# Adjacency residual-norm layer: another operator order at start and end, and column sums of four weight tiles formed by VectorE

## What was changed

Batch 0 forms its operator as later batches do (rows scaled, transposed, copied), by single graphs, with ten warming matmul pairs ahead of it in place of four. Denominators are guarded and inverted in halves. The products w2 times gamma of tiles 0 to 3 are summed by VectorE into one tile, which is split and added to the column sums by two matmuls in the projection of graph 1; tiles 4 to 7 stay with TensorE. At the end the variance's epsilon is put into the statistics of the first half, the last matmul stands two terms later, and the last graph is normalised and stored in two halves, the second by ScalarE's queue. The diff, cut to its core:

```diff
+                    sp.dma_start(out[NB - 1, :, g], t_sb[:, g]).then_inc(stored, 16)
                 else:
                     sp.wait_ge(end_ready, 1)
-                sp.dma_start(out[NB - 1, :, g], t_sb[:, g]).then_inc(stored, 16)
-            sp.wait_ge(stored, 16 * (NB - 1 + GB))
+                    sp.dma_start(out[NB - 1, :, g, :DI // 2], t_sb[:, g, :DI // 2]).then_inc(stored, 16)
+            sp.wait_ge(stored, 16 * (NB + GB))
...
                 for half, ready in enumerate((beht_first_ready, beht_last_ready)):
-                    pe.wait_ge(ready, b + 1)
+                    if b > 0 or half == 1:
+                        pe.wait_ge(ready, b + 1)
                     for i in range(HALF):
                         g = half * HALF + i
+                        if b == 0 and half == 0:
+                            pe.wait_ge((beht_graph_ready, ready)[i], 1)
                         last = pe.matmul(s_and_d[half][:, i], ht_sb[:, g], beht_w[:, g], start=True, stop=True)
                     last.then_inc(s_done, 1)
...
-                    pe.wait_ge(ready, b)
+                    pe.wait_ge(ready, b + 1)
...
             def add_column_sums(ht):
-                if ht == 0:
+                if ht < GAMMA_TILES:
+                    return
+                if ht == GAMMA_TILES:
                     pe.wait_ge(ones_r_ready, 1)
-                pe.matmul(p_agg[:], ones_r[:], w2h[:, ht], start=ht == 0, stop=False)
-                last = pe.matmul(p_agg[:], ones_r[:], w2l[:, ht], start=False, stop=ht == HT - 1)
-                if ht == HT - 1:
-                    last.then_inc(colsum_done, 1)
+                pe.matmul(p_agg[:], ones_r[:], w2h[:, ht], start=ht == GAMMA_TILES, stop=False)
+                pe.matmul(p_agg[:], ones_r[:], w2l[:, ht], start=False, stop=False)
+
+            def add_part_sum():
+
+                pe.wait_ge(sum_high_ready, 1)
+                pe.matmul(p_agg[:], ones_r[:], sum_high[0], start=False, stop=False)
+                pe.wait_ge(sum_low_ready, 1)
+                pe.matmul(p_agg[:], ones_r[:], sum_low[0], start=False, stop=True).then_inc(colsum_done, 1)
...
+                if (i, ht) == PART_AT and first:
+                    add_part_sum()
...
-                if i == GB and ht == 3:
+                if i == GB and ht == LAST_HALF_AT:
                     aggregate_y(b, of_batch[GB - 1])
...
-            keep_warm(4)
-            first_d_columns()
-            first_operator()
+            keep_warm(10)
+            operator(0)
             keep_warm(2)
+            pe.wait_ge(ident_ready, 1)
+            transpose_operator(0)
+            keep_warm(0)
             first_hidden()
...
-            copy_d_rows()
+            copy_gt(0)
...
+                        if ht == 6:
+                            act.wait_ge(gamma_steps, GAMMA_TILES)
+                            act.activation(sum_high[0], gamma_sum, ACT.Copy).then_inc(sum_high_ready, 1)
...
+            act.wait_ge(end_ready, 2)
+            act.dma_start(out[NB - 1, :, GB - 1, DI // 2:], t_sb[:, GB - 1, DI // 2:]).then_inc(stored, 16)
...
+            def first_edge_scales():
+
+                def compared(g):
+                    dve.tensor_scalar(ht_sb[:, g], adjt_sb[:, g], 0.0, 0.0, ALU.not_equal, ALU.add,
+                                      accum_out=deg[:, g:g + 1]).then_inc(ht_ready, 1)
+
+                def guarded(half):
+                    dve.wait_ge(ht_ready, HALF * (half + 1))
+                    dve.tensor_scalar(degs[:, halves[half]], deg[:, halves[half]], 1.0, None, ALU.max)\
+                       .then_inc(be_steps, 1)
+
+                def inverted(half):
+                    dve.wait_ge(be_steps, (1, 3)[half])
+                    dve.reciprocal(be[:, halves[half]], degs[:, halves[half]]).then_inc(be_steps, 1)
+
+                def edges_scaled(g):
+                    return dve.tensor_scalar(beht_w[:, g, :P], ht_sb[:, g], be[:, g:g + 1], None, ALU.mult)
+
+                dve.wait_ge(adj_loaded, 16)
+                dve.tensor_copy(beht_w[:, :, P], adjt_sb[:, :, 0]).then_inc(w_ready, 1)
+                compared(0)
+                compared(1)
+                compared(2)
+                guarded(0)
+                compared(3)
+                inverted(0)
+                guarded(1)
+                dve.wait_ge(be_steps, 2)
+                edges_scaled(0).then_inc(beht_graph_ready, 1)
+                inverted(1)
+                edges_scaled(1).then_inc(beht_first_ready, 1)
...
+            def first_operator():
+
+                def denominators(half):
+                    graphs = halves[half]
+                    dve.wait_ge(s_done, half + 1)
+                    dve.tensor_scalar(dsafe[:, graphs], s_and_d[half][:, :, P], TINY, None, ALU.max)\
+                       .then_inc(d_steps, 1)
+                    dve.tensor_scalar(above[:, graphs], s_and_d[half][:, :, P], 0.0, None, ALU.is_gt)\
+                       .then_inc(d_steps, 1)
+                    dve.tensor_copy(counts[:, graphs], s_and_d[half][:, :, P + 1]).then_inc(d_steps, 1)
+
+                def inverse(half):
+                    graphs = halves[half]
+                    dve.wait_ge(d_steps, 4 * half + 1)
+                    dve.reciprocal(dinv[:, graphs], dsafe[:, graphs]).then_inc(d_steps, 1)
+
+                def scaled(g):
+                    half = g // HALF
+                    return dve.tensor_scalar(g_sb[:, g], s_and_d[half][:, g % HALF, :P], dinv[:, g:g + 1],
+                                             above[:, g:g + 1], ALU.mult, ALU.mult)
+
+                denominators(0)
+                inverse(0)
+                dve.wait_ge(d_steps, 4)
+                scaled(0)
+                denominators(1)
+                scaled(1).then_inc(g_first_ready, 1)
+                inverse(1)
+                dve.wait_ge(d_steps, 8)
+                scaled(2)
+                scaled(3).then_inc(g_last_ready, 1)
+                dve.tensor_tensor(drec, dinv, above, ALU.mult).then_inc(d_steps, 1)
+                dve.wait_ge(d_steps, DREC_STEPS)
+                dve.tensor_tensor(g_sums[:, 0], counts, drec, ALU.mult).then_inc(d_steps, 1)
...
+                n = D_STEPS * b
...
-                    dve.wait_ge(d_steps, n + 3 * half + 1)
-                    dve.reciprocal(drec[:, graphs], dsafe[:, graphs]).then_inc(d_steps, 1)
-                dve.wait_ge(d_steps, n + 6)
-                dve.tensor_tensor(drec, drec, above, ALU.mult).then_inc(d_steps, 1)
-                if b > 1:
-
-                    dve.wait_ge(gt_done, 2 * (b - 1))
-                dve.wait_ge(d_steps, n + 7)
-                for half, graphs in enumerate(halves):
-                    dve.tensor_tensor(g_sums[:, b % 2, graphs], s_and_d[half][:, :, P + 1], drec[:, graphs], ALU.mult)\
-                       .then_inc(d_steps, 1)
-                for g in range(HALF):
-                    last = dve.tensor_scalar(g_sb[:, g], s_and_d[0][:, g, :P], drec[:, g:g + 1], None, ALU.mult)
-                last.then_inc(g_first_ready, 1)
+                    dve.tensor_copy(counts[:, graphs], count).then_inc(d_steps, 1)
+                    dve.wait_ge(d_steps, n + 4 * half + 1)
+                    dve.reciprocal(dinv[:, graphs], dsafe[:, graphs]).then_inc(d_steps, 1)
+                if b > 0:
+
+                    dve.wait_ge(gt_done, 2 * b)
+                dve.wait_ge(d_steps, n + 4)
+                dve.tensor_scalar(g_sb[:, 0], s_and_d[0][:, 0, :P], dinv[:, 0:1], above[:, 0:1], ALU.mult, ALU.mult)
+                dve.wait_ge(d_steps, n + 8)
+                dve.tensor_tensor(drec, dinv, above, ALU.mult).then_inc(d_steps, 1)
+                dve.tensor_scalar(g_sb[:, 1], s_and_d[0][:, 1, :P], dinv[:, 1:2], above[:, 1:2], ALU.mult, ALU.mult)\
+                   .then_inc(g_first_ready, 1)
+                dve.wait_ge(d_steps, n + DREC_STEPS)
+                dve.tensor_tensor(g_sums[:, b % 2], counts, drec, ALU.mult).then_inc(d_steps, 1)
...
+            def add_gamma(ht):
+                dve.wait_ge(w2_loaded[ht // (HT // 2)], 16)
+                if ht == 0:
+                    dve.tensor_scalar(gamma_sum, w2_stage[ht], gammac[:, ht:ht + 1], None, ALU.mult)\
+                       .then_inc(gamma_steps, 1)
+                else:
+                    dve.wait_ge(gamma_steps, ht)
+                    dve.scalar_tensor_tensor(gamma_sum, w2_stage[ht], gammac[:, ht:ht + 1], gamma_sum,
+                                             ALU.mult, ALU.add).then_inc(gamma_steps, 1)
...
+            def guard_variance(piece):
+
+                dve.wait_ge(bns_ready, piece.n + 1)
+                dve.tensor_scalar(bns[:, piece.g, 2:3], bns[:, piece.g, 2:3], EPS * DI, None, ALU.add)\
+                   .then_inc(guarded, 1)
...
+            first_edge_scales()
             first_operator()
-            first_operator_sums()
...
+            add_gamma(0)
+            add_gamma(1)
...
+                        if 0 < ht < 3:
```

(114 more changed lines are left out.)

## What the kernel has to compute

```python
H = (adj != 0); w = adj[:, 0, :]                      # 128 graphs, 128 x 128
Dn = H @ w;  Dn = where(Dn > 0, 1 / Dn, 0)
Be = H.sum(axis=1);  Be = where(Be > 0, 1 / Be, 0)
conv(x, W, b) = Dn * (H @ (Be * (H.T @ (x @ W.T)))) + b
h = relu(conv(x, W1, b1))                             # x: 128 x 512, W1: 1024 x 512
h = layer_norm(h) * gamma + beta
y = conv(h, W2, b2) + x                               # W2: 512 x 1024
out = layer_norm(x + y)                               # no scale, no shift
```

## The kernel as it stood

| | |
|---|---|
| Time, median of 3 runs | 232.38 us (232.37 to 232.79) |
| The profiled execution's own time; its span | 232.45 us; 230.9 us |
| TensorE matmul busy | 219.4 us (95%) |
| VectorE busy | 174.5 us (76%) |
| ScalarE busy | 111.6 us (48%) |
| GpSimd busy | 23.9 us (10%) |
| Share of TensorE in the chain that ended last | 87% |
| Granted TensorE clock, mean of the core | 0.992 |

### One profiled run, no edit

One profiled execution on the slowest core, in us unless ns is written; L12 is line 12 of the kernel. 1 busy time (PEld: TensorE's weight loads), 2 busy tenths in 40 slices (PEclk: granted clock), 3 DMA queues, 4 the chain that ended last, 5 costly groups with the idle time before them and its releaser, 6 DMA issues.

```text
span 230.9 us, 3905 instructions; the slowest of 8 cores (229.2 to 230.9 us)
## 1 busy us (share of the span) xinstructions
PE 219.4 (95%) x1067; PEld 184.9 (80%) x1067; DVE 174.5 (76%) x395; ACT 111.6 (48%) x185; POOL 23.9 (10%) x42
## 2 busy tenths in 40 slices
PE   4999999999999999999999999999999999999960
PEld 3988888888888888888888888888888888888840
DVE  4276999897999689948757699948667688856881
ACT  2356979621425796812134796712125797302140
POOL 1000000000111230001022130001022230010221
PEclk9999999999999999999999999999999999999996
DMA  6999314100000008300400003000000012000017
GB/s 121 289 299 215 128 47 135 50 1 0 3 0 0 1 33 230 151 0 13 173 0 0 3 38 146 0 0 3 0 0 1 4 64 118 0 3 1 1 49 133
DMA packets 6213, 14.15 MB, mean 61 GB/s; under 512 B 560, under 2 KB 560, under 8 KB 5808
## 3 DMA queue, kind: packets, MB, share of 16 engines
q1 hardware_dynamic: 6192, 13.91, 20.8%
HBM read 9.71 MB, written 4.19 MB: 60 GB/s over the span
## 4 chain that ended last, share of the span: by engine, by line
PE 87%; DVE 4%; issue 2%; DMA 1%; ACT 1%; POOL 1%; DVEq 0%; POOLq 0%; ACTq 0%
PE p_main L383 12%; PE p_main L387 12%; PE p_main L382 12%; PE p_main L515 8%; PE p_main L517 8%; PE p_main L516 8%; PE p_at L374 6%; PE p_main L421 3%; PE p_stat L515 2%; PE p_stat L517 2%; PE p_stat L516 2%; DMA adjt_sb<-adjt 1%; DVE resid L907 1%; PE p_agg L477 1%; PE p_agg L475 1%
## 5 line engine op out<-in xcount | busy, mean ns | idle before, releaser
L382 PE MATMUL p_main<-ath,w1h 128*128 128x512 f32 x120 | 47.0, 391 | 0.0
L383 PE MATMUL p_main<-ath,w1l 128*128 128x512 f32 x120 | 46.7, 389 | 0.0
L387 PE MATMUL p_main<-atl,w1h 128*128 128x512 f32 x120 | 46.7, 389 | 0.0
L515 PE MATMUL p_main<-w2h,rh 128*128 128x512 f32 x96 | 38.6, 402 | 0.0
L517 PE MATMUL p_main<-w2h,rl 128*128 128x512 f32 x96 | 37.5, 390 | 0.0
L516 PE MATMUL p_main<-w2l,rh 128*128 128x512 f32 x96 | 37.4, 390 | 0.0
L988 DVE TENSOR_TENSOR rl<-rr,rh 128x512 fp32r<-128x512 f32 x32 | 22.0, 689 | 9.3 <-ACT rr L620 9.3
L688 ACT ACTIVATE yh<-centred,small 128x512 fp32r<-128x512 f32 x15 | 10.8, 720 | 33.5 <-POOL small L1105 17.9
L615 ACT ACTIVATE rh<-p_main,vectors_sb 128x512 fp32r<-128x512 f32 x32 | 21.8, 682 | 10.3 <-PE p_main L387 10.3
L387 PEld LDWEIGHTS p_main<-atl,w1h 128*128 128x128 f32 x120 | 22.5, 188 | 4.7
L383 PEld LDWEIGHTS p_main<-ath,w1l 128*128 128x128 f32 x120 | 22.5, 188 | 4.6
(11 more groups left out here) (158 smaller groups left out, 354.3 us busy)
## 6 DMA issues: line engine op xcount, KB each, us to landing
x_sb<-x SPq DMA_DIRECT2D x3, 1024.0 KB, 6.8
out<-t_sb SPq DMA_DIRECT2D x3, 1024.0 KB, 4.1
adjt_sb<-adjt SPq DMA_DIRECT2D x4, 256.0 KB, 3.2
x_sb<-x SPq DMA_DIRECT2D x4, 256.0 KB, 6.5
x_sb<-w2t SPq DMA_DIRECT2D x1, 1024.0 KB, 11.0
resid<-w1t SPq DMA_DIRECT2D x2, 512.0 KB, 11.9
t_sb<-w2t SPq DMA_DIRECT2D x1, 1024.0 KB, 9.3
out<-t_sb SPq DMA_DIRECT2D x4, 256.0 KB, 3.9
```

Of the source, the lines that this page charges most:

```text
L382: pe.matmul(p_main[ht % MAIN][:], w1h[:, dt, cols], ath[:, dt], start=dt == 0, stop=False)
L383: pe.matmul(p_main[ht % MAIN][:], w1l[:, dt, cols], ath[:, dt], start=False, stop=False)
L387: last = pe.matmul(p_main[ht % MAIN][:], w1h[:, dt, cols], atl[:, dt], start=False, stop=dt == DT - 1)
L515: pe.matmul(acc, rh[:, ht, rows], w2h[:, ht, piece.cols], start=ht == 0, stop=False)
```

## Timing with the edit

Change in run time: +0.82%.

The changed kernel takes 234.5 us (median of 4 runs, 233.99 to 234.81) against 232.5 us in the same runs: ratio 1.0082, 95% interval 1.0058 to 1.0106. It is slower by 2.0 us.

What follows compares the result with a forecast made beforehand. TensorE was taken to bound the kernel, with VectorE as full in the first batch. Start -1.6, end -0.5 and first batch +2.6 gave +0.5 us on 232.38: 232.9 us, range 230.9 to 234.5.

Steps and rivals of the forecast that it cites:

- The start: First batch's operator: no broadcast of denominators by TensorE, each graph started as it is ready; about 1.6 us gained.
- VectorE's passes outweigh the saved matmuls: First batch, up to first aggregation of y: four passes and a split on VectorE; 1.5 to 3.7 us longer, 2.6 likeliest.
- VectorE's idle time from 42 to 45 us: First batch: VectorE's idle time there gives back at most about 1.1 us of its added work.
- ScalarE held by passes that stand ahead of the edge scales: First batch: ScalarE's later relus go out some 2.5 us later; last hidden tile and first projection's last products wait.
- The saved matmuls: Column sums in the first batch: six TensorE matmuls fewer, net, saving at best 1.4 us.
- the fast side: First batch: VectorE's passes fit into waits, ScalarE isn't held, six matmuls count in full: 228.9 us; faster given 0.30.
- The end: Last chain: variance addition dropped and two halves stored; about 0.5 us gained.

## Looking back

### Why the prediction had the direction right, one term too small and one of the wrong sign

**The main cause.** The kernel became slower, 234.5 us against 232.5, because batch 0 gives VectorE four more passes over a tile and a split where VectorE is already full (21.36 us busy in the 22 us from 20 to 42 us, before), and TensorE comes to wait for VectorE. TensorE, which had shown no wait between 12 and 219 us, waits 0.9 us on a relu, 1.4 us on the low part of a W2 tile and 1.2 us on the block sums (VectorE's partial sums of the hidden layer). With the column sums put back on TensorE and all else of the change kept, the three waits vanish and the kernel takes 230.95 us, 3.55 us less; the stretch from the first hidden product to the first aggregation of y (G y, behind the second projection) returns from 50.05 to 46.63 us, which is what it was before (46.64).

The Trainium skill's Perfetto Trace Analysis (Optimizing Scalar/DVE Operations) says that where VectorE is saturated, handing some of its work to ScalarE, or even to GpSimd, may make sense. No run here did that; the change did the reverse and gave a saturated VectorE more work, and that stretch became 3.4 us longer.

**The start (forecast 1.6 us gained): right in size.** The first hidden product comes at 11.77 us in place of 13.55 (median of the cores), 1.8 us earlier. With the new operator order alone it comes at 11.89 us and the kernel took 230.5 us against 232.31. Which part of the new order gains how much (no broadcast through TensorE, single graphs, more warming pairs) was not tried one by one.

**VectorE's passes outweigh the saved matmuls (forecast: batch 0 1.5 to 3.7 us longer, 2.6 the likeliest): the mechanism right, the size too small.** Batch 0 became 3.4 us longer. The timelines of the changed kernel and of the one with the column sums put back, each counted from its first hidden product (medians of the cores), show where. The four passes make VectorE 2.6 us later and the split 0.6 us, as forecast. A copy on ScalarE, which the forecast left out, adds 0.5 us: it makes the high part of VectorE's sum, takes 0.63 us and stands ahead of ScalarE's last relu, for which VectorE then waits 0.69 us in place of 0.42. The forecast also allowed for up to 1.1 us given back by VectorE's idle time from 42 to 45 us. That was 0.7 us of waits for ScalarE (0.32 and 0.41); in the changed kernel these waits are longer (0.50 and 0.69), so nothing came back. Together the block sums end 3.7 us later (40.97 us after the first hidden product against 37.28). TensorE had 0.8 us of slack there (forecast 0.9; its matmul on them starts 0.94 us after their end with the sums put back, 0.15 us in the changed kernel). Behind the block sums the stretch is 0.5 us longer (8.93 us against 8.43), as the two matmuls that add VectorE's sum stand there. That gives 3.7 - 0.8 + 0.5 = 3.4 us. The share of the copy is read from the timeline; no run took the copy out alone. The two earlier waits of TensorE don't add to this sum: what TensorE waits there, it waits less at the block sums.

**ScalarE held by passes that stand ahead of the edge scales (forecast: its later relus some 2.5 us late, and TensorE waiting for them): it happened, but is not what sets the time.** Its wait there grew from 1.08 to 2.31 us, and TensorE waited 0.9 us on a relu. With the passes moved behind the edge scales it was 1.04 us again, and the kernel still took 234.52 us: TensorE waited 2.5 us on the low parts of W2 and 1.2 us on the block sums. Between the two places that were tried, the amount counts and not the place.

**The saved matmuls (forecast at best 1.4 us for six, in full only on the fast side): the bound was right and far from reached.** With tiles 0 to 3 left out of the sums altogether, eight matmuls fewer and nothing added on VectorE, the kernel took 230.49 us, 0.46 us less than with all column sums on TensorE, where the matmuls are 1.8 us long; the ranges of the two overlap, and up to VectorE's end the traces show 0.2 us. TensorE then waits on the block sums (0.6 us) and on the low part of y (0.2 us), both VectorE's.

**The end (forecast 0.5 us gained): wrong in sign.** That step counted the dropped addition and the halved store, and left out that the new program order lets VectorE's instructions wait for each other. The order costs 0.6 us up to the last half of y and the rest gives back 0.1 us: the dropped addition shortens the path from the last statistics to the normalisation from 1.27 to 1.01 us, and the normalisation in halves takes 0.73 us in place of 0.55. The halved store gains nothing that shows: a store of 256 KB took 3.9 us (median), the two of 128 KB in the changed kernel took 3.2 and 4.2 us, and the second was issued 0.33 us after the first. Which of the moved instructions costs how much was not tried one by one.

**The sum.** Forecast -1.6 - 0.5 + 2.6 = +0.5 us, 232.9; measured by stretches -1.8 + 3.4 + 0.4 (the end, up to VectorE's last instruction) = +2.0 us, which is the difference of the times. The last stores are left out of this: behind VectorE's last instruction the span goes on for 2.9 to 4.2 us before and 2.8 to 4.6 us after, from core to core. 234.5 us is the upper edge of the range that was given; the two misses lie on the same side, so they did not cancel.

### What to carry to other kernels

Ask of an engine that is to take over work what it does in just that stretch, not over the span: VectorE was at 76% of the span and at 97% of the window that mattered. Ask the same of an engine that stands between the two: ScalarE's copy of 0.63 us cost 0.5 us. A saving on the engine that never waits is worth no more than the slack of the next chain behind it: eight matmuls dropped and not replaced gave at most 0.5 us of their 1.8. Taken apart, a mixed change may hold a good part: the operator order alone made the kernel 0.8% faster.

### What was not expected of the hardware

- A TensorE wait lengthens its stretch by the idle time shown and some 0.2 to 0.3 us more. 0.94 us shown made the way from the operator's matmuls to the next hidden tile 1.26 us longer (2.07 against 0.81). 1.40 us made the way from that tile to the next batch's first product G x 1.7 us longer, once the eight matmuls that left it are counted back (12.29 + 1.82 - 12.40). 1.19 us made the way from there to the block sums' matmul 1.37 us longer (4.99 against 3.62). Part of it is the overlap: a matmul's record is 0.39 us long where the next starts 0.23 us after it, so the idle time shown begins 0.16 us late.
- On VectorE an instruction over 512 float32 elements with a record of 0.68 us let one that doesn't need its result start 0.59 to 0.61 us after it, and one that needs it 0.78 us after it (217.14 to 217.92 us in the kernel with the column sums put back and the new end). The record's length says neither.
- In the first microseconds the operator's first four matmul records, of 130 columns, took 1.21 us on all eight cores with four warming pairs, and the products for the denominators, ahead of them. With ten pairs they took 0.61 to 0.72 us on six cores and 1.07 us on two. The granted clock reads 1.00 in all of these, so the rows don't tell why.
